# Openings of two attention stages: row padding, load semaphores, score banks and the order of the first bias row

## What was changed

In the gated attention the padding memsets are gone: products contract over the rows that exist (98 for keys, 60 for gates), and GpSimd sets only the two rows of ones in k. Loads are issued at once, q and k count on one semaphore, gi, gj and v on another; scoring waits for the first alone. The first six tiles of head 1, which run while no head attends, use six score banks as head 0 does, and the first attention waits until their exponentials are done. In the relative attention v has its own semaphore, waited on at the values, one constant load is split in two, and the first bias row is moved ahead of the third head's loads.

```diff
+    OPENING = NC * AHEAD
+    key_rows = bias_rows + 2
-        s_rows = [ph.sem(f"rows{r}") for r in range(3)]
-        s_ops = [ph.sem(f"ops{r}") for r in range(3)]
-        n_loads = sum(len(x) for x in loads.values()) + 1
+        s_ones = ph.sem("ones")
+        s_qk, s_gates_v = ([ph.sem(f"{n}{r}") for r in range(3)] for n in ("qk", "gatesv"))
+        n_qk = sum(len(loads[name]) for name in "qk")
+        n_gates_v = sum(len(loads[name]) for name in ("gi", "gj")) + 1
+        gate_rows = sum(n for _, _, n, _ in loads["gi"])
...
+        def wide(h, t):
+            return h.n == 0 or h.n == 1 and t < AHEAD
...
-            return bank(range(GATE[-1] + 1) if h.n == 0 else SCORE_A, t, c)
+            return bank(range(GATE[-1] + 1) if wide(h, t) else SCORE_A, t, c)
...
-        def set_rows(eng, r):
-            fills = (("k", bias_rows, 128, 0.0), ("q", bias_rows, 128, 0.0), ("gi", 0, 128, 0.0), ("gj", 0, 128, 0.0),
-                     ("k", bias_rows, bias_rows + 2, 1.0))
...
                 def load(s, r):
-                    if s < 3:
-                        sp.wait_ge(s_rows[r], 5)
...
-                for r in range(1, 3):
-                    set_rows(pool, r)
+                for r in range(3):
+                    pool.memset(words(ops["k"][bias_rows:key_rows, r, :]), 1.0).then_inc(s_ones, 1)
...
-                        pe.wait_ge(s_ops[h.buf], 16 * n_loads * h.turn + 16 * n_loads)
+                        pe.wait_ge(s_qk[h.buf], 16 * n_qk * (h.turn + 1))
...
-                    banks = GATE[-1] + 1 if h.n == 0 else NA
+                    banks = GATE[-1] + 1 if wide(h, t) else NA
...
-                    product(bank(SCORE_B, t, c), "k", "q", 128, h.buf, t, c).then_inc(s_keys_scored, 1)
+                    product(bank(SCORE_B, t, c), "k", "q", key_rows, h.buf, t, c).then_inc(s_keys_scored, 1)
...
-                    product(bank(GATE, t, c), "gj", "gi", 128, h.buf, t, c).then_inc(s_gate, 1)
+                    product(bank(GATE, t, c), "gj", "gi", gate_rows, h.buf, t, c).then_inc(s_gate, 1)
...
                     pe.wait_ge(s_bias_row, 16 * one.n + 16)
+                    pe.wait_ge(s_gates_v[one.buf], 16 * n_gates_v * (one.turn + 1))
+                    if one.n == 0:
+                        pe.wait_ge(s_ones, 3)
+                        pe.wait_ge(s_exped, CHUNKS + OPENING + NA)
...
-                set_rows(dve, 0)
...
-        LOADS = 4 + 4 + 4 + 2
-        CONSTANTS = 2
+        LOADS, V_LOADS = 4 + 4 + 4, 2
+        CONSTANTS = 3
...
-                        sp.dma_start(v[:, r, tiles, :], v_dram[h, :, tiles, :]).then_inc(s_head[r], 16)
+                        sp.dma_start(v[:, r, tiles, :], v_dram[h, :, tiles, :]).then_inc(s_v[r], 16)
...
-                for h in range(RING):
-                    load(h)
+                load(0)
+                load(1)
                 bias_row(0)
+                load(2)
...
                 def values(u, m):
+                    if m == 0:
+                        pe.wait_ge(s_v[u % RING], 16 * V_LOADS * (u // RING + 1))
```

More of the change, by code:

```diff
@@ L79, in __exit__ @@
             self.nc.all_engine_barrier()
+EXP_LN, SQRT, SILU = "natural_log_exp_and_others", "sqrt_and_others", "silu_and_others"
 def spans(total, width):
@@ L1774, in nothing @@
             pass
-        def set_rows(eng, r):
-            fills = (("k", bias_rows, 128, 0.0), ("q", bias_rows, 128, 0.0), ("gi", 0, 128, 0.0), ("gj", 0, 128, 0.0),
-                     ("k", bias_rows, bias_rows + 2, 1.0))
-            for n, (name, at, end, value) in enumerate(fills):
-                eng.memset(words(ops[name][at:end, r, :]), value).then_inc(s_rows[r], 1)
-                eng.wait_ge(s_rows[r], n + 1)
         def steps(eng, run, sums=nothing, logs=nothing, parts=nothing, turn=nothing, flush=nothing, begin=nothing,
@@ L1832, in load @@
                 def load(s, r):
-                    if s < 3:
-                        sp.wait_ge(s_rows[r], 5)
-                    for name, parts in loads.items():
-                        for dram, part, n, at in parts:
+                    for name, s_landed in (("q", s_qk), ("k", s_qk), ("gi", s_gates_v), ("gj", s_gates_v)):
+                        for dram, part, n, at in loads[name]:
                             src = dram[part].rearrange("(h r) n -> h r n", r=n)[s]
-                            sp.dma_start(words(ops[name][at:at + n, r, :]), src).then_inc(s_ops[r], 16)
-                    sp.dma_start(v[:, r, :, :], v_dram[s]).then_inc(s_ops[r], 16)
+                            sp.dma_start(words(ops[name][at:at + n, r, :]), src).then_inc(s_landed[r], 16)
+                    sp.dma_start(v[:, r, :, :], v_dram[s]).then_inc(s_gates_v[r], 16)
                 def bias_row(h):
@@ L2174, in relative_attention @@
         s_stored, s_zstored = ([ph.sem(f"{n}{r}") for r in range(2)] for n in ("stored", "zstored"))
-        s_head, s_bias_row = ([ph.sem(f"{n}{r}") for r in range(RING)] for n in ("head", "brow"))
-        LOADS = 4 + 4 + 4 + 2
-        CONSTANTS = 2
+        s_head, s_v, s_bias_row = ([ph.sem(f"{n}{r}") for r in range(RING)] for n in ("head", "v", "brow"))
+        LOADS, V_LOADS = 4 + 4 + 4, 2
+        CONSTANTS = 3
         def query_bank(n):
@@ L2208, in load @@
                         put(kx[X_ROW:X_REST, r, :], ind[0:2 * BY, :])
-                        put(ky[Y_COL:Y_ROWS, r, :], ind[2 * BY:, :])
+                        put(ky[Y_COL:Y_BIAS, r, :], ind[2 * BY:2 * BY + 2 * BX, :])
+                        put(ky[Y_BIAS:Y_ROWS, r, :], ind[2 * BY + 2 * BX:, :])
                     put(kx[0:dh, r, :], k0)
```

## What the kernel has to compute

```
# layer 1, n = 2304 tokens
attn = softmax(q @ k.T * scale)                  # over keys
gw = softmax(q @ gp.T / t)                       # 20 group prototypes of a head
attn = attn * (gw @ gw.T)
attn = attn / (attn.sum(axis=queries) + 1e-08)
x = x + (attn @ v) @ W_proj
# layer 3
attn = softmax(q * SCALE @ k.T + rel_h[..., :, None] + rel_w[..., None, :])
x = x + (attn @ v) @ proj_w + proj_b
```

## Where the time went without the edit

| what | value |
|---|---|
| time, median of 2 runs | 3797.69 us (3746.37 and 3849.01) |
| profiled execution, its own time | 3760.81 us |
| its span, slowest of 8 cores | 3759.0 us (others from 3723.4) |
| PE busy | 2898.3 us (77%) |
| DVE busy | 2719.6 us (72%) |
| ACT busy | 1926.7 us (51%) |
| one head's loads, gated attention | q 3 x 288 KB, k 3 x 288 KB, gi 3 x 180 KB, gj 3 x 180 KB, v 288 KB |
| first window 3380 to 3390 us of the second attention's loads | 186 GB/s, DMA share 1.02 |

### Its profile

How to read it: one execution, slowest core, us unless ns; L and a number is a source line. 1 busy time by engine, 2 the same in 40 slices (tenths; PEclk the granted TensorE clock), 3 DMA queues, 4 the chain that set the end, 5 groups by cost and what they waited for, 6 DMA issues and landing times. The chain is left out here.

```text
span 3759.0 us, 41403 instructions; the slowest of 8 cores (3723.4 to 3759.0 us)
## 1 busy us (share of the span) xinstructions
PE 2898.3 (77%) x12534; PEld 1559.8 (41%) x12534; DVE 2719.6 (72%) x5817; ACT 1926.7 (51%) x4170; POOL 887.0 (24%) x757
## 2 busy tenths in 40 slices
PE   7843777777775896478889888888889879663996
PEld 4411333333332554234444444444444445442774
DVE  5745899999993334579999999998989748621341
ACT  1346333333332212488999999998989512010232
POOL 1000677677771220200000000000000022210464
PEclk9965899999997996579999999999999979775798
DMA  2144888889992043501011110111100010168361
GB/s 71 51 145 159 190 188 196 173 189 190 193 163 97 28 163 124 129 1 33 7 38 38 38 35 5 38 38 38 38 1 5 17 49 1 61 176 149 56 111 39
DMA packets 144348, 325.04 MB, mean 86 GB/s; under 512 B 61414, under 2 KB 67354, under 8 KB 130846
## 3 DMA queue, kind: packets, MB, share of 16 engines
q1 hardware_dynamic: 144124, 322.39, 36.1%
HBM read 245.36 MB, written 77.42 MB: 86 GB/s over the span
## 5 line engine op out<-in xcount | busy, mean ns | idle before, releaser
L1993 ACT ACTIVATE at_junk<-at_ps,at_nmax 128x464 bf16<-128x464 f32 (+1 forms) x1080 | 695.4, 668 | 113.4 <-DVE at_nmax L2074 97.4
L2074 DVE TENSOR_REDUCE at_nmax<-at_ps 128x1 f32<-128x464 f32 (+1 forms) x1080 | 681.1, 634 | 96.8 <-PE at_ps L1888 96.2
L2039 DVE SCALAR_TENSOR_TENSOR at_w<-at_ps,at_e 128x464 f32<-128x464 f32 (+1 forms) x1080 | 675.9, 628 | 53.4 <-issue 22.3
L1888 PE MATMUL at_ps<-at_k,at_q 96*128 96x464 f32 (+1 forms) x1080 | 506.3, 483 | 163.3 <-ACT at_junk L1993 98.8
L1989 ACT ACTIVATE at_e<-at_ps 128x464 f32<-128x464 f32 (+1 forms) x1080 | 586.9, 548 | 86.0 <-PE at_ps L1888 82.8
L663 POOL TENSOR_TENSOR ss_read<-ss_state,ss_cb 128x768 f32<-128x768 f32 x288 | 520.6, 1809 | 139.2 <-DMA ss_cb<-c_rows 104.6
L735 ACT ACTIVATE ss_ps<-ss_dt,ss_a_rate 128x768 f32<-128x768 f32 x288 | 260.9, 906 | 481.8 <-DVE ss_state L789 477.8
L1888 PE MATMUL at_ps<-at_q,at_k 128*128 128x464 f32 (+1 forms) x1080 | 462.7, 430 | 30.7 <-ACT at_e L1989 26.2
L698 PE MATMUL ss_ps<-ss_read,ss_idn 128*128 128x512 f32 (+1 forms) x1152 | 433.2, 500 | 48.9 <-POOL ss_read L663 48.0
L1888 PE MATMUL at_ps<-at_gi,at_gj 128*128 128x464 f32 (+1 forms) x1080 | 420.7, 389 | 1.1 <-DVE at_w L2039 0.7
L1888 PEld LDWEIGHTS at_ps<-at_k,at_q 96*128 96x128 f32 x1080 | 221.6, 206 | 388.7 <-ACT at_junk L1993 326.1
(11 more groups left out here) (241 smaller groups left out, 3780.4 us busy)
## 6 DMA issues: line engine op xcount, KB each, us to landing
ss_cb<-c_rows SPq DMA_DIRECT2D x576, 192.0 KB
split<-qk_p SPq DMA_DIRECT2D x12, 1152.0 KB, 7.0
at_q<-split SPq DMA_DIRECT2D x36, 288.0 KB
at_k<-split SPq DMA_DIRECT2D x36, 288.0 KB
u<-ci_ut SPq DMA_DIRECT2D x6, 1152.0 KB, 4.3
si_ut<-u SPq DMA_DIRECT2D x2, 3456.0 KB, 14.3
dt<-si_dt SPq DMA_DIRECT2D x6, 1152.0 KB
du<-si_ut SPq DMA_DIRECT2D x6, 1152.0 KB
```

Source lines behind the costliest of these rows:

```text
L1888: return pe.matmul(out, ops[lhs][0:rows, buf, tile * 128:(tile + 1) * 128], ops[rhs][0:rows, buf, part(c)], start=True, stop=True)
L1993: act.activation(junk[:, (NC * (ta + k) + c) % (GATE[-1] + 1), 0:chunks[c][1]], score_bank(a, ta + k, c), ACT.Exp, bias=nmax[:, ta + k, c: ...
L2039: dve.scalar_tensor_tensor(w[:, t % WB, part(c)], bank(GATE, t, c), 1.0, e[:, (NC * t + c) % EB, 0:chunks[c][1]], ALU.mult, ALU.mult, accu ...
L2074: dve.tensor_reduce(nmax[:, ta + k, c:c + 1], score_bank(a, ta + k, c), AX.X, ALU.max, negate=True).then_inc(s_max_taken, 1)
```

## Expected

It took the start of two pipelines, not either engine's total work, to bind the kernel where the change acts. Gains of 37 + 4 + 27 = 68 us from 3746 gave about 3680, put at 3685 us, range 3650 to 3735 us.

## Measured

Slower: a run takes 24.3% more time than it did.

| what | before | after |
|---|---|---|
| time, median | 3780.05 us (10 runs) | 4659.19 us (11 runs) |
| ratio after / before | | 1.2434, 95% interval 1.2373 to 1.2495 |
| span of the profiled execution | 3759.0 us | 4653.8 us |
| its own time | 3760.81 us | 4655.61 us |
| mean granted TensorE clock, all cores | 0.886 to 0.892 | 0.678 to 0.684 |

The change made the kernel 24% slower. A single run on eight cores can come out some per cent longer when one die is disturbed; the ratios leave such runs out, and where a kernel has two or three runs the undisturbed one is named beside the median. These lines are from the first two parts of the page after: busy time by engine, then the span in 40 slices of 116 us each, in tenths.

The account below looks back on a forecast made before the run.

Parts of the forecast that it names:

- The step that failed: Gated attention: dropped rows do not change a product's columns, so nothing was counted for them.
- The rival: Gated attention: products of 60 and 98 rows lower TensorE's clock for stretches, about 3850 us; all slower outcomes 0.06.
- The opening of the gated attention: Start of the gated attention: 24 us from earlier scoring plus 13 us before the first attention product, 37 us gained.
- No wait for memsets and a start on q and k alone: Gated attention, before the first score product: 12.3 us of memset wait goes, another 11 to 12 us from fewer loads; 24 us.
- six banks: Gated attention, head 1's 30 chunks before the first attention product: 40 us become some 27, a gain of 13 us.
- The 12.3 us of waiting for memsets: Gated attention, queue before its first load: this wait goes whole.
- 14 us were expected to remain: Gated attention, loads before TensorE's first product: scoring needs only q and k, so some 14 of 25.6 us remain.
- The pace of head 0's scoring: Gated attention: head 0's 90 products take 55.1 us, 0.61 us each, and stay as they are.
- The opening of the relative attention: Start of the relative attention: 4 us from not waiting for v plus 27 us from the earlier bias row.
- The bias row ahead of the third head's loads: Relative attention: row still passes the second head's loads; first key product near 3454 us in place of 3481.7, 27 us gained.
- Not waiting for v: Relative attention: v is the last issued of head 0's loads; not waiting for it gains about 4 us.
- The 68 us forecast for the openings: Both attentions' openings: 37 + 4 + 27 us, expected to reach the end of the kernel; a gain of 1.8%.

## Review

### Why the prediction was wrong

**The step that failed** was the one that said that the dropped rows do not change a product's columns, so nothing is counted for them. The columns are indeed the same. What the step had wrong is the conclusion: fewer rows in the gate product keep TensorE's clock at its lower level, and they set the products further apart at the same clock. The first was priced at nothing in the sum and at six in a hundred in the chances, the second at nothing anywhere. Together they cost 968 us between the first and the last key product.

**The main cause** of the measured outcome, 4659.19 us in place of 3780.05 (ratio 1.2434, interval 1.2373 to 1.2495), is that the gate products contract over 60 rows in place of 128. With that, the mean granted clock from the first to the last key product is 0.50, its lower level (1.2 GHz), in place of 0.96, and TensorE, whose products also follow each other less closely, becomes the engine that all others wait for. That the rows do it is shown both ways: the kernel before with the gate rows alone cut took 4750.13 us (clock 0.51 over the same part), and the changed kernel with all rows put back took 3665.94 us (clock 0.96). With nothing but the two row counts changed, gates and keys, the kernel before went to 4722.27 us, so no part of the new opening is needed for the loss. From the first to the last key product the stage went from 1346.9 to 2315.3 us, 968 us more, and the openings gave 83 us back.

**Why so much.** VectorE and ScalarE set the pace before, at 94 and 93% busy from 2000 to 2200 us, with TensorE at 90% right behind them. After, TensorE is the sole limit: it is busy 199.6 of 200 us, and VectorE 124.5. The unit to count in is the chunk, which has a key, a score and a gate product of 464 columns each (448 in one chunk of five), and two groups of eight value products for every five chunks. Before, with 128 rows and while the clock was still 0.50, the three products started 0.39 us apart, 1.16 us for the three (1650.09 to 1651.25 us). With the gate products alone over 60 rows, and also at 0.50 (1637.00 to 1638.75 us in that trace), the gate starts 0.52 us after the score, the key 0.68 us after the gate and the score 0.55 us after the key, 1.75 us for the three, because the weights of the gate and of the key are no longer loaded beside the product ahead of them. A group of value products adds 1.1 us (1629.22 to 1630.33 us after), 0.44 us a chunk. So by an estimate from these rows a chunk takes 2.19 us after (measured 2.14, 2315.3 over 1080), and would take 1.6 us at the lower clock with the rows kept, some 1730 us for the part: about 380 of the 968 us are the lower clock as such, and the other 590 are the wider distances at that clock. At the upper clock the distances alone would have cost little: in a short spell at clock 0.98 with 60 rows the three took 1.08 us (2230.85 to 2231.93 us), which with 0.25 us for the values (0.62 us a group at clock 1.00, 1701.24 to 1701.86 us before) is 1.33 us, against the 1.25 that a chunk took before. No run kept the clock low with the rows kept, or high with the rows cut, so the split is an estimate. What is shown is the sum.

**Busy is not the same as active.** The busy time of TensorE in the profile says that a product occupied it, not how much of its 128 rows worked, nor how long it waited for weights: the same key product over 128 rows at clock 0.50 is recorded with 0.59 us where its weights were loaded ahead and with 0.75 us where they were not. After the change TensorE showed 199.6 of 200 us at clock 0.51, and was as full from 1650 to 3900 us, without the clock coming up for more than short spells. The Trainium skill, "TensorE: Matmul & The Clock Gate", Part 1 (The HAM clock gate), calls the throttled state the default, which activity releases, and says that the gate goes by how busy the engine has been recently. The first half agrees with the traces here: the clock rose from 0.50 when the attention's products began (0.70 from 1640 to 1660 us, 0.98 from 1650 to 1700 us, before). Of the second, this case shows that a full busy row is not enough; with 64 or 60 rows in one long product of three it stayed down, with 96 it did not. The same page of the Trainium skill, in its table "Why this matters for your kernels", says that a single product over 32 rows takes the time of one over 128. The records of single products agree, as far as 60 rows: at clock 0.50, where the weights are not loaded ahead, 0.75 us stand for 60 rows and for 128, and 0.76 for 96. For a stream of products that is not the whole price, as the distances above show. There was a hint in the trace before: over the first head's scoring, whose products have 96 rows, TensorE showed 49.0 of 50 us busy at clock 0.50 (1550 to 1600 us).

**What holds the clock down is not settled.** In every run where it stayed down, the gate products had 60 or 64 rows and the distances were wide too; in every run where it came up, they were 0.39 us at the lower level. The distances cannot be all of it, for with 98 rows in the keys or 96 in the gates they did not change and the mean clock still fell from 0.96 or 0.97 to 0.92 to 0.94. Nor are the rows all of it: in the relative attention before, with products over 112 to 128 rows, TensorE was busy 10.00 of 10 us from 3490 to 3500 us and again from 3500 to 3510 us, and the clock was 0.50 in both.

**The rival was right in kind and wrong in size.** The prediction named the clock as its strongest way to the other side, but with the lower level for stretches and a time of about 3850 us, and gave all slower outcomes 0.06. The clock stayed down for all of the stage but short spells. (It also took TensorE for over 90% busy there; it was 1161 of 1300 us from 1700 to 3000 us, 89%, which changes little.) The trace before could have sized much of the loss: the three products started 0.39 us apart while the clock was still low, and that pace held for the whole part gives the 1730 us above, 380 us more. Doubling the busy time, 1.8 times 1347 us, gives 2420 us, close to the 2315 measured, but by luck: it knows nothing of the wider distances.

**The opening of the gated attention: right in sum, each part off by some 3 us, and the two misses cancel by luck.** No wait for memsets and a start on q and k alone were forecast to bring 24 us, six banks 13 us, together 37. The traces show 37.6: the first score product comes 11.1 us after the load of the identity, the stage's first DMA, in place of 38.3, which is 27 us, and from there to the first key product it takes 84.8 us in place of 95.2, which is 10. The 12.3 us of waiting for memsets went whole, as forecast. Between the first load of q and the first score product 14 us were expected to remain, and 10.7 did (25.6 before). The pace of head 0's scoring, 0.61 us a product, stayed as it was, as forecast.

**The opening of the relative attention: right in kind, too small.** The bias row ahead of the third head's loads was put at 27 us. From the first score product to the first key product the time fell from 63.2 to 34.3 us, 28.9 us less. The row was expected to have to pass the second head's loads still; it did not, as the last of these was issued by 4354.0 us and the row left at 4372.1 us, and its landing in q was issued 1.2 us after it left, 10.8 us before the change. Not waiting for v was put at 4 us; the first score product came 31.9 us after the identity's load in place of 48.2, 16 us less. Two parts of the change act there, v's own semaphore and the constant's load split in two, and the queue was also less blocked: it issued the last load that the first product needs by 10.9 us after the stage's start, and by 19.9 us before. Which part did it was not tried.

With the rows put back and all else as changed, the kernel is 2.1% faster than before (ratio 0.9789, interval 0.9736 to 0.9842), 79 us of 3751 by the ratio. The 68 us forecast for the openings belong to that kernel and come close to it; the interval reaches from 1.6 to 2.6%. In it the memsets are back too, but only the loads of gi, gj and v wait for them.

### What to carry to other kernels

Rows that hold only zeros may carry the clock and the overlap of weight loads with products. Before dropping them, or before packing a product into fewer rows, look at TensorE's busy share in that stage: where a doubled busy time no longer fits beside the other engines, the loss can be far above what the memsets ever cost (here 968 us against some 12), and a kernel with that one edit alone must be timed. When busy time rises with an unchanged number of products, read the granted clock of the stage first, and then the distances from start to start of the same products at the same clock: equal mean durations within one trace do not show that a product's price is unchanged. And a change of several parts should be split in the forecast by what can multiply (a clock over a whole stage) and what can only add (an opening), because the first kind decides.

### What the runs showed of the hardware

- The clock depends on the rows of a product and not on busy time alone: gate products over 60 or 64 rows gave 0.50 to 0.52 from 2000 to 2200 us with TensorE 199.1 to 199.6 of 200 us busy; over 96 and 128 rows it was 0.94 and 0.97, with 179.1 and 180.2 us busy. Whether the rows act by themselves or by the wider distances that came with them at 60 and 64 is not settled.
- At the same clock of 0.50, products around a gate product over 60 or 64 rows started 0.52, 0.68 and 0.55 us apart, and 0.39 us apart where it had 96 or 128: with few rows the weight loads no longer ran beside the product ahead of them.
- A step from 128 to 98 rows in the keys, or to 96 in the gates, left the distances alone but took the mean clock of the part from 0.96 or 0.97 to 0.92 to 0.94, some 25 us on the cores of one profile each.
- Cutting one long product in three was enough to keep the clock down, and the rest rows that kept it up held zeros; rows with other contents were not tried.
- The state lasted: in the trace after, no stretch of 200 us from 1800 to 3600 us showed more than 0.51, with TensorE busy at least 199.4 us of each.
